# The last feed-forward stage with its routing done group by group

**Profiler page.** How to read it: one execution, slowest core, us unless ns; L and a number is a source line. 1 busy time by engine, 2 the same in 40 slices (tenths; PEclk the granted TensorE clock), 3 DMA queues, 4 the chain that set the end, 5 groups by cost and what they waited for, 6 DMA issues and landing times. The chain is left out here.

```text
span 2101.8 us, 39932 instructions
## 1 busy us (share of the span) xinstructions
PE 1780.7 (85%) x14208; PEld 1278.7 (61%) x14208; DVE 1077.7 (51%) x3392; ACT 861.9 (41%) x1849; POOL 856.0 (41%) x1273
## 2 busy tenths in 40 slices
PE   6999999999969899999996039992777985897698
PEld 3676766676657577777775028771555652665476
DVE  4666676666637555555554003335664332253555
ACT  3656566666625343444341014334441334443221
POOL 1444444444416434444442764445444454024032
PEclk9999999999969899999996569995667996997799
DMA  7000000000030000000001122214101211000000
GB/s 279 1 2 1 2 1 2 1 1 1 1 127 0 1 2 2 2 2 2 2 2 2 52 61 59 58 36 145 46 2 20 74 62 28 1 1 1 0 18 23
DMA packets 56744, 59.18 MB, mean 28 GB/s; under 512 B 20786, under 2 KB 50771, under 8 KB 55523
## 3 DMA queue, kind: packets, MB, share of 16 engines
q1 hardware_dynamic: 48898, 40.45, 6.4%
q0 software_dynamic: 6656, 13.74, 1.9%
q10 hardware_dynamic: 1008, 2.56, 0.3%
HBM read 40.90 MB, written 23.28 MB: 31 GB/s over the span
## 5 line engine op out<-in xcount | busy, mean ns | idle before, releaser
L1554 POOL TENSOR_TENSOR att_E<-att_E,att_rec 128x256 f32<-128x256 f32 x128 | 78.4, 613 | 335.4 <-DVE att_rec L1475 335.4
L1447 DVE CUSTOM_DVE_ANT_0 att_E<-att_S,later_keys 128x128 f32<-128x128 f32 (+1 forms) x512 | 152.3, 354 | 93.8 <-PE att_S L1345 89.7
L1518 ACT ACTIVATE att_E<-att_E,att_mx 128x128 f32<-128x128 f32 (+1 forms) x512 | 189.2, 443 | 5.2 <-DVE att_mx L1447 5.2
L1134 DVE TENSOR_TENSOR ffn_H<-ffn_up_ps,ffn_G 128x704 f32<-128x704 f32 (+1 forms) x72 | 56.9, 792 | 247.2 <-ACT ffn_G L1023 241.5
L1511 ACT ACTIVATE att_PT<-att_T 128x768 f32<-128x768 f32 x128 | 103.7, 810 | 171.9 <-PE att_T L1355 171.9
L1201 POOL DMA_INDIRECT back<-ffn_YS,ffn_XG x112 | 107.2, 957 | 144.6 <-DVE ffn_YS L1149 127.0
L1849 POOL TENSOR_TENSOR att_E<-att_E,att_mx 128x512 f32<-128x512 f32 x64 | 66.7, 1042 | 176.3 <-DVE att_mx L1758 174.3
L954 PE MATMUL ffn_up_ps<-w_f_up,ffn_XGT 128*128 x368 | 131.9, 498 | 3.8 <-DVE ffn_H L1134 2.6
L1555 POOL TENSOR_TENSOR att_E<-att_E,att_rec 128x512 f32<-128x512 f32 x128 | 133.0, 1039 | 0.0
L1466 DVE COPY att_QK<-att_pj 128x512 f32<-128x512 f32 x128 | 88.5, 691 | 62.9 <-PE att_pj L1382 62.9
L1023 ACT ACTIVATE ffn_G<-ffn_up_ps 128x704 f32<-128x704 f32 (+1 forms) x72 | 48.7, 677 | 175.0 <-PE ffn_up_ps L954 175.0
(11 more groups left out here) (346 smaller groups left out, 4230.4 us busy)
## 6 DMA issues: line engine op xcount, KB each, us to landing
ffn_XG<-rows SPq DMA_DIRECT2D x112, 65.0 KB, 1.9
ffn_XS<-back SPq DMA_DIRECT2D x24, 256.0 KB, 4.9
rows<-in_f_pad SPq DMA_DIRECT2D x1, 4680.0 KB, 29.3
w_f_up<-in_f_up SPq DMA_DIRECT2D x1, 2816.0 KB, 11.8
rows<-in_f_pad SPq DMA_DIRECT2D x1, 2600.0 KB, 36.4
w_f_up<-in_f_up SPq DMA_DIRECT2D x1, 2304.0 KB, 8.3
xT_a<-in_xT SPq DMA_DIRECT2D x1, 2048.0 KB, 11.3
x_tok<-in_x_tok SPq DMA_DIRECT2D x1, 2048.0 KB, 15.7
```

Of the source, the lines that this page charges most:

```text
L1447: nc.vector.tensor_tensor_reduce(E[:, g % NE, h, cols], S[:, h, cols], hidden, 1.0, 3e38, ALU.add, ALU.min, mx[:, g % 2, h, q:q + 1]).then ...
L1518: ex = nc.scalar.activation(e, e, ACT.Exp, bias=mx[:, g % 2, h, q:q + 1], scale=-1.0)
```

**Starting point.**

| what | value |
|---|---|
| time, median of 3 runs | 2105.11 us (2103.55 to 2106.91) |
| profiled execution: its own time | 2103.58 us |
| profiled execution: span of the trace | 2101.8 us |
| busy share of the span: PE, DVE, ACT, POOL | 85%, 51%, 41%, 41% |
| last stage: start of its first matmul | 1932.64 us |
| last stage: end of its last matmul | 2092.5 us |
| instructions in the program | 39932 |

**Computes.**

```python
    def _L3_ffn_ref(x, router_w, wg_r, wu_r, wd_r, wg_s, wu_s, wd_s):
        ...
        gs = jnp.einsum('td,ndm->tnm', flat, wg_s)
        us = jnp.einsum('td,ndm->tnm', flat, wu_s)
        out = jnp.einsum('tnm,nmd->td', jax.nn.silu(gs) * us, wd_s)
        logits = (flat @ router_w).astype(jnp.float32)
        probs = jax.nn.softmax(logits, axis=-1)
        weights, indices = jax.lax.top_k(probs, TOP_K)
        weights = weights / (weights.sum(axis=-1, keepdims=True) + 1e-09)
        comb = jnp.sum(jax.nn.one_hot(indices, N_ROUTED, dtype=x.dtype) * weights[..., None], axis=1)
        g = jnp.einsum('td,edm->tem', flat, wg_r)
        u = jnp.einsum('td,edm->tem', flat, wu_r)
        h = jax.nn.silu(g) * u
        h = h * comb[:, :, None]
        out = out + jnp.einsum('tem,emd->td', h, wd_r)
        return out.reshape(orig_shape)
    ...
    x = _layernorm(x + _L3_ffn_ref(x, ...), axis=-1)
```

**Patch.**

`last_ffn_layer` takes the place of `wide_ffn_layer` for this stage. Logits, top two, softmax, weights and turns are done for a group of four tiles amid the chunks of the group before; the shared chunk comes first in a group and not last; the turns come behind the output products of that chunk; the spread weights have banks of their own (`bc_ps`), which also take the turns, and the logits go into the next group's half of `out_ps`. `HT` has three buffers for two, the residual is one addition for four tiles, and ScalarE normalises two of a group's four tiles. All of the stage is written out without a loop of the engines. The diff, cut to its core:

```diff
+def last_ffn_layer(nc, stage, xT_in, x_tok, k, w_sem, w_count, gate_w, w_up, w_down, select, act, out_dram):
+    E, G4, NG, PER = 16, 4, NT // 4, 5
+    W = G4 * P
...
+        HT = m.sb("HT", [P, 3, W])
...
+        gate_ps = m.ps("gate_ps", [P, 2, W])
+        up_ps = m.ps("up_ps", [P, 2, W])
+        out_ps = m.ps("out_ps", [P, 2, G4, C])
+        bc_ps = m.ps("bc_ps", [P, 2, W])
...
+        N = NG * PER
...
+        def _(pe):
+            pe.wait_ge(w_sem, w_count)
+
+            def logits(g):
+                if due(count := g - 1):
+                    pe.wait_ge(acc_done, count)
+                lg_ps = out_ps[:, g % 2, :, :].rearrange("p t c -> p (t c)")
+                for tile in range(G4):
+                    mm = nc.tensor.matmul(lg_ps[:, tile * E:(tile + 1) * E], xT_in[:, (G4 * g + tile) * P:(G4 * g + tile + 1) * P], gate_w,
+                                          start=True, stop=True)
+                mm.then_inc(logits_done, 1)
+
+            logits(0)
+            pe.wait_ge(hi_ready, 1)
+            pe.wait_ge(lo_ready, 1)
+            pe.wait_ge(sel_ready, 1)
+            for n in range(N + 2):
+                g, r = n // PER, n % PER
+                if n < N:
+                    b = n % 2
+                    first_col, second_col = (1024, 1152) if r == 0 else ((r - 1) * P, 512 + (r - 1) * P)
+                    if r == 0:
+                        pe.wait_ge(x_hi_ready, g + 1)
+                        pe.wait_ge(x_lo_ready, g + 1)
+                    if due(count := n - 1):
+                        pe.wait_ge(h_ready, count)
+                    for ps, start in ((gate_ps, first_col), (up_ps, second_col)):
+                        cols = slice(start, start + P)
+                        nc.tensor.matmul(ps[:, b, :], w_hi[:, cols], x_hi[:, g % 2, :], start=True, stop=False)
+                        nc.tensor.matmul(ps[:, b, :], w_hi[:, cols], x_lo[:, g % 2, :], start=False, stop=False)
+                        mm = nc.tensor.matmul(ps[:, b, :], w_lo[:, cols], x_hi[:, g % 2, :], start=False, stop=True)
+                    mm.then_inc(up_done, 1)
+                    if r > 0:
+                        if r == 1:
+                            pe.wait_ge(cT_lo_ready, g + 1)
+                        nc.tensor.matmul(bc_ps[:, r % 2, :], sel[:, r - 1, :], cT_hi[:, g % 2, :], start=True, stop=False)
+                        nc.tensor.matmul(bc_ps[:, r % 2, :], sel[:, r - 1, :], cT_lo[:, g % 2, :], start=False, stop=True)\
+                          .then_inc(bc_done, 1)
+                    if r == 3 and g + 1 < NG:
+                        logits(g + 1)
+                if 0 <= n - 2 < N:
+                    i = n - 2
+                    g2, r2 = i // PER, i % PER
+                    pe.wait_ge(h_ready, i + 1)
+                    if r2 == 0 and due(count := g2 - 1):
+                        pe.wait_ge(acc_done, count)
+                    chunk = 4 if r2 == 0 else r2 - 1
+                    for tile in range(G4):
+                        mm = nc.tensor.matmul(out_ps[:, g2 % 2, tile, :], HT[:, i % 3, tile * P:(tile + 1) * P], w_down[:, chunk, :],
+                                              start=(r2 == 0 and tile == 0), stop=(r2 == PER - 1), skip_group_check=True)
+                    mm.then_inc(down_done, 1)
+                if n < N and r == 0:
+                    pe.wait_ge(comb_ready, g + 1)
+                    if due(count := n - 1):
+                        pe.wait_ge(h_ready, count)
+                    for tile in range(G4):
+                        mm = nc.tensor.transpose(bc_ps[0:E, 1, tile * P:(tile + 1) * P], comb[:, tile, :], k["ident"])
+                    mm.then_inc(cT_done, 1)
...
+            def exponentials(g):
+                act_eng.wait_ge(route, g + 1)
+                nc.scalar.activation(ex[:, :, :], ex[:, :, :], ACT.Exp).then_inc(exp_done, 1)
+
+            def normalise(g):
+                act_eng.wait_ge(scale_ready, g + 1)
+                if g >= 2:
+                    act_eng.wait_ge(stored[g % 2], 16 * (g // 2))
+                for tile in range(2):
+                    xn = nc.scalar.activation(XN[:, g % 2, tile, :], ACC[:, g % 2, tile, :], ACT.Identity, bias=BI[:, g % 2, tile, :],
+                                              scale=RS[:, g % 2, tile, :])
+                xn.then_inc(act_xn, 1)
+
+            exponentials(0)
+            for n in range(N):
+                g, r = n // PER, n % PER
+                act_eng.wait_ge(up_done, n + 1)
+                if n >= 2 and (n - 2) % PER == 0:
+                    act_eng.wait_ge(h_ready, n - 1)
+                elif n >= 2:
+                    act_eng.wait_ge(gu_ready, 4 * ((n - 2) // PER) + (n - 2) % PER)
+                nc.scalar.activation(G[:, n % 2, :], gate_ps[:, n % 2, :], act).then_inc(g_ready, 1)
+                if r == 0:
+                    act_eng.wait_ge(cT_done, g + 1)
+                    if due(count := 4 * (g - 1)):
+                        act_eng.wait_ge(bc_done, count)
+                    nc.scalar.activation(cT_hi[:, g % 2, :], bc_ps[0:E, 1, :], ACT.Copy).then_inc(cT_hi_ready, 1)
+                if r == 3 and g + 1 < NG:
+                    exponentials(g + 1)
+                if r == 4 and g >= 1:
+                    normalise(g - 1)
+            normalise(NG - 1)
...
+            def route_first(g):
+                dve.wait_ge(logits_done, g + 1)
+                lg_ps = out_ps[:, g % 2, :, :].rearrange("p t c -> p (t c)")[:, 0:G4 * E]
+                if due(count := g):
+                    dve.wait_ge(comb_ready, count)
+                link(nc.vector.tensor_copy(lg[:, :, :].rearrange("p t e -> p (t e)"), lg_ps))
+                for tile in range(G4):
+                    mx = nc.vector.max(top8[:, tile, :], lg[:, tile, :])
+                link(mx)
+                nc.vector.tensor_tensor(ex[:, :, :], lg[:, :, :], top8[:, :, 0:1].to_broadcast([P, G4, E]), ALU.subtract).then_inc(route, 1)
+                for tile in range(G4):
+                    mx = nc.vector.max_index(idx8[:, tile, :], top8[:, tile, :], lg[:, tile, :])
+                link(mx)
...
+                link(nc.vector.tensor_tensor(first[:, :, :], first[:, :, :], second[:, :, :], ALU.add))
+
+            def route_second(g):
+                dve.wait_ge(exp_done, g + 1)
+                if due(count := g):
+                    dve.wait_ge(cT_done, count)
+                nc.vector.tensor_tensor(second[:, :, :], first[:, :, :], ex[:, :, :], ALU.mult)
+                link(nc.vector.tensor_reduce(rt[:, :, 0:1], ex[:, :, :], AX.X, ALU.add))
+                nc.vector.tensor_reduce(rt[:, :, 1:2], second[:, :, :], AX.X, ALU.add)
...
+                nc.vector.tensor_tensor(comb[:, :, :], second[:, :, :], rt[:, :, 3:4].to_broadcast([P, G4, E]), ALU.mult)\
+                  .then_inc(comb_ready, 1)
+
+            def finish_group(g):
+                q = g % 2
+                dve.wait_ge(down_done, PER * (g + 1))
+                if due(count := g - 1):
+                    dve.wait_ge(act_xn, count)
+                    dve.wait_ge(pool_xn, count)
+                nc.vector.tensor_tensor(ACC[:, q, :, :], out_ps[:, q, :, :], x_tok[:, G4 * g:G4 * g + G4, :], ALU.add).then_inc(acc_done, 1)
...
+            route_first(0)
+            route_second(0)
+            for n in range(N):
+                g, r = n // PER, n % PER
+                b = n % 2
+                dve.wait_ge(g_ready, n + 1)
+                if due(count := n - 2):
+                    dve.wait_ge(down_done, count)
+                if r == 0:
+                    nc.vector.tensor_tensor(HT[:, n % 3, :], up_ps[:, b, :], G[:, b, :], ALU.mult).then_inc(h_ready, 1)
+                    dve.wait_ge(cT_hi_ready, g + 1)
+                    nc.vector.tensor_tensor(cT_lo[:, g % 2, :], bc_ps[0:E, 1, :], cT_hi[:, g % 2, :], ALU.subtract).then_inc(cT_lo_ready, 1)
+                else:
+                    nc.vector.tensor_tensor(GU[:, b, :], up_ps[:, b, :], G[:, b, :], ALU.mult).then_inc(gu_ready, 1)
+                    dve.wait_ge(gu_ready, 4 * g + r)
+                    dve.wait_ge(bc_done, 4 * g + r)
+                    nc.vector.tensor_tensor(HT[:, n % 3, :], GU[:, b, :], bc_ps[:, r % 2, :], ALU.mult).then_inc(h_ready, 1)
+                if r == 2 and g >= 1:
+                    finish_group(g - 1)
+                if r == 3 and g + 1 < NG:
+                    route_first(g + 1)
+                if r == 4 and g + 1 < NG:
+                    route_second(g + 1)
+            finish_group(NG - 1)
...
+                    for tile in range(2, G4):
+                        xn = nc.gpsimd.tensor_scalar(XN[:, q, tile, :], ACC[:, q, tile, :], NM[:, tile, :], RS[:, q, tile, :], ALU.add,
+                                                     ALU.mult)
+                    xn.then_inc(pool_xn, 1)
...
@@ -2506,9 +2806,8 @@
             state_space_layer(nc, "ssm", xT[0], xT[1], x_tok, k, w.sem["ssm"], w.count["ssm"],
```

(158 more changed lines are left out.)

**After the run.** The edit saved 0.94% of the run time.

The changed kernel takes 2087.42 us (median of 4 runs, 2086.53 to 2087.51), against 2104.44 us before in the same comparison (2103.55 to 2106.91): a ratio of 0.9906, 95% interval 0.9879 to 0.9934, about 17 us less. The forecast was 2089.

What follows compares the result with a forecast made beforehand. TensorE was taken to bound the last stage, first in a head of routing, then in full-clock groups. Terms -34.7 + 6.0 + 3.6 + 4.0 - 0.9 + 5.6 = -16.4 us gave 2089 us, range 2081 to 2099.

Steps and rivals of the forecast that it cites:

- 34.7 us of the head go: Last stage's start, 40.9 us of routing before any chunk: the first chunk then waits only for split inputs, saving 34.7 us.
- Logits and turns come back on TensorE at full clock, 6.0 and 3.6 us: Within the groups: seven groups' logits at 0.86 us each add 6.0 us, eight times four turns at 0.45 us each 3.6.
- The first chunks run 8 us at half clock and lose 4 us: Start of the chunks: the clock rises only some 8 us into the busy stretch, adding 4.0 us.
- Exp between the Silus costs 5.6 us through a wait of 0.8 us a group: Seven later groups: the second table load delays the fifth chunk's Silu about 1 us, weights come 0.8 us late, adding 5.6.
- The end sheds 0.9 us: End of the stage: two of four normalisations, in 1.73 us, move from GpSimd to ScalarE, saving about 0.9 us.

**Why the forecast came out near, and which terms were off.**

The main cause is shown: the stage's first chunk had stood behind the routing of all tiles, and now starts 6.26 us after the first logits and not 40.86. With the routing alone put back ahead of the chunks, and every other edit kept, the kernel took 2102.44 us, 0.9975 of the kernel before, against 0.9906 for the whole change, and 14.0 of the stage's 15.9 us were lost again.

- *34.7 us of the head go.* The trace shows 34.6. The new start is set, as forecast, by GpSimd's split of the first inputs, for which TensorE waits 4.40 us.
- *Logits and turns come back on TensorE at full clock, 6.0 and 3.6 us.* They measured 0.92 and 0.37 us a group, 6.4 us over seven groups, and 3.3 over eight with the first at half clock. Halving the row of the logits, taken at a clock of 0.50, gave 0.86 us and was the right way to price them. The row of the turns had a mean of 0.58 and counted matmuls that overlap, so half of it, 0.45 us, was a little too much.
- *The first chunks run 8 us at half clock and lose 4 us.* This is the step that failed. The 8 us were carried over from the stretch of turns in the kernel before, where the clock rose 8.2 us after its start. Here it stayed at 0.50 for 11.9 us after the first chunk's start; less 0.8 us of wait in it, half of that is some 5.5 us, an estimate. Two idle products in the gap before it changed neither the rise (11.7 us) nor the time (0.9909). With the logits of all tiles directly ahead of the first chunk, 13.8 us of them, the clock rose 7.9 us after the chunk's start. So the length of the stretch does not carry over from one place to another: it was mis-sized by about 1.5 us, and what sets it stays open.
- *Exp between the Silus costs 5.6 us through a wait of 0.8 us a group.* The mechanism was right, the size too large. With Copy for Exp, so without the loads, the stage was 3.4 us shorter and the groups 0.46 to 0.53 us each. In one such group the products for the last Silu ended near 2040.3 us and the Silu began at 2040.86, held back by some 0.5 us, where 1 us had been estimated.
- *The end sheds 0.9 us.* It fell from 9.3 to 8.2 us.

The sum by measured terms is -34.6 + 6.4 + 3.3 + 5.5 + 3.4 - 1.1 = -17.1 us; the stage measured -15.9. Of the 1.2 us between them 0.8 is TensorE's wait for the first group's weights, which the forecast did not have. The two mis-sized terms, 1.5 us too small and 2.2 too large, mostly cancelled, so part of the closeness is luck. The further microsecond of the whole time lies ahead of the stage in the two profiled runs, in code that is the same in both.

On the table loads, the Trainium skill's page "ScalarE: Activation LUTs", section "What ACT_TABLE_LOAD costs", gives about 1283 ns for the load and a further 1380 ns of drain, 2.66 us for a switch. The load agrees with this trace (1.28 us); the drain does not show here, where the next Silu begins 1.31 us after Exp's end (2039.55 to 2040.86).

How far moving work under the chunks can go was also seen: with all logits ahead and only the rest by groups, the kernel took 2096.48 us, mostly since TensorE then waited 13.9 us for weights, 3.6 in the changed kernel. With GpSimd's split of the next inputs moved out of the routing's way as well, it took 2089.68 us. A group without its logits then took 16.50 us, against 16.77 with them in the changed kernel: most of their 0.92 us fills time in which TensorE would have waited for the routing chain.

**What to carry to other kernels.**

Work of one engine that stands ahead of a stage as one block can be cut by group and put amid another engine's chunks; what comes back is its own time on the bounding engine at that stretch's clock, plus what its dependent chain outlasts the slot it is given. Follow that chain through every engine, with the table loads that a foreign function brings into a stretch of ScalarE: about 0.5 us a group here, removed when the function was. The time of a small instruction measured where its neighbours are idle need not hold beside another engine's long one.

**What the runs showed of the hardware.**

VectorE's addition of two 128x64 masks took 0.22 us alone and 1.34 us beside GpSimd's 1.29 us subtraction, ending just after it (2051.74 and 2051.66 us); with the subtraction moved away it took 0.22 us again, and the stage fell by 4.7 us. In the changed kernel's first group the same shows on the start's path, where nothing else hides it:

```profile
1932.78 2.88 POOL L1059 TENSOR_TENSOR ffn_w_lo<-w_f_up,ffn_w_hi 128x1280 fp32r<-128x1280 f32 x1 [4.05 <-ACT ffn_w_hi L933]
1934.04 1.70 DVE L988 TENSOR_TENSOR ffn_ex<-ffn_lg,ffn_top 128x64 f32<-128x64 f32 x1
1936.29 1.26 POOL L1067 TENSOR_TENSOR ffn_x_lo<-xT_b,ffn_x_hi 128x512 fp32r<-128x512 f32 x1
1936.35 1.22 DVE L992 CAST ffn_idx<-ffn_idx 128x8 f32<-128x8 uint32 x1
```

The subtraction of 1.70 us ends at 1935.74, GpSimd's at 1935.66; the same line takes 0.23 us in later groups. The cast of 1.22 us ends at 1937.57, GpSimd's split at 1937.55. By these rows the routing of the first group is long for this reason, and TensorE waits 0.81 us for it; no run moved GpSimd's work away here.

The Trainium skill's page "SBUF — State Buffer", section "Who interferes with whom", says that VectorE and GpSimd share a pair of ports that is held for a whole instruction, and that a VectorE instruction with two SBUF inputs contends with a GpSimd instruction that reads SBUF. The 1.34 us against 0.22 us above agree with it.

The granted clock rose 11.9 us after the first chunk's start in the changed kernel, 11.7 with the gap before it filled, and 7.9 us (1945.96 to near 1953.9) where 13.8 us of logits at a clock of 0.50 stood ahead of the chunks. No run separates what makes the difference.
